# Pre-norm attention and FFN block: the order of loads, weight work and bias sums at the beginning rearranged

**Trace summary.** How to read it: one execution, slowest core, us unless ns; L and a number is a source line. 1 busy time by engine, 2 the same in 40 slices (tenths; PEclk the granted TensorE clock), 3 DMA queues, 4 the chain that set the end, 5 groups by cost and what they waited for, 6 DMA issues and landing times.

```text
span 425.4 us, 9067 instructions
## 1 busy us (share of the span) xinstructions
PE 394.9 (93%) x3022; PEld 359.8 (85%) x3022; DVE 347.7 (82%) x878; ACT 306.0 (72%) x600; POOL 306.1 (72%) x314
## 2 busy tenths in 40 slices
PE   1849699999999999999999999999999999999886
PEld 0636498989899898989899898989899998988785
DVE  3697978888888888888889888888889886886965
ACT  1647859778786969788786969788786869575330
POOL 2165365978788896978787896969787896955542
PEclk9988889999999999999999999999999999999999
DMA  6600002050504032040505031140505020202022
GB/s 210 270 7 2 1 8 93 15 186 2 197 2 194 5 114 85 37 160 0 197 0 197 0 128 69 49 148 0 197 0 197 0 100 2 99 2 96 4 101 99
DMA packets 6230, 34.82 MB, mean 82 GB/s; under 512 B 896, under 2 KB 1856, under 8 KB 2368
## 3 DMA queue, kind: packets, MB, share of 16 engines
q1 hardware_dynamic: 5584, 33.95, 21.0%
q10 hardware_dynamic: 624, 0.59, 0.5%
HBM read 17.76 MB, written 16.78 MB: 81 GB/s over the span
## 4 chain that ended last, share of the span: by engine, by line
PE 85%; DVE 6%; DMA 3%; issue 1%; ACT 1%; SPq 1%; POOL 1%; DVEq 0%; ACTq 0%; POOLq 0%
PE acc L910 43%; PE acc L899 19%; PE stage L861 12%; PE spread L861 7%; PE logit L947 4%; DMA x_tok<-in_L_attn_x_dram 3%; DVE ln_stats L587 1%; DVE u_ch L674 1%; DVE w_sq L647 1%; PE logit L861 1%; DVE u_lo L680 1%; DVE x1t_lo L539 1%; ACT u_hi L410 0%; PE logit L963 0%; DVE x L704 0%
## 5 line engine op out<-in xcount | busy, mean ns | idle before, releaser
L315 POOL TENSOR_TENSOR x<-x,z_scaled 128x512 f32<-128x512 f32 x60 | 78.0, 1315 | 16.2 <-ACT z_scaled L420 16.1
L308 POOL TENSOR_TENSOR u_lo<-u_ch,u_hi 128x1024 fp32r<-128x1024 f32 x29 | 69.8, 2406 | 16.4 <-ACT u_hi L410 16.0
L374 POOL TENSOR_TENSOR x_tok<-x_tok,bias 128x2048 f32<-128x2048 f32 x16 | 73.7, 4605 | 0.0
L392 ACT ACTIVATE x1t_hi<-stage 128x1024 fp32r<-128x1024 f32 x31 | 31.9, 1029 | 43.3 <-PE stage L861 43.3
L441 ACT ACTIVATE xn<-x_tok,ln_rstd 128x256 f32<-128x256 f32 x124 | 53.0, 507 | 6.0 <-POOL ln_rstd L333 6.0
L910 PE MATMUL acc<-wo_hi,u_hi 128*128 128x256 f32 x256 | 54.0, 293 | 2.5 <-DVE u_lo L680 1.5
L320 POOL TENSOR_TENSOR ln_m<-ln_stats 128x8 f32<-128x8 f32 (+1 forms) x33 | 7.0, 212 | 68.4 <-DVE ln_stats L713 41.7
L910 PE MATMUL acc<-wf_hi,x1t_hi 128*128 128x256 f32 x256 | 55.4, 298 | 0.1
L647 DVE SCALAR_TENSOR_TENSOR w_sq<-w_sq,spread 128x1024 f32<-128x1024 f32 x32 | 39.0, 1220 | 20.0 <-PE spread L861 20.0
L333 POOL TENSOR_TENSOR ln_rstd<-ln_var,neg_half 128x8 f32<-128x8 f32 (+1 forms) x33 | 53.3, 1615 | 2.6
L910 PE MATMUL acc<-wo_hi,u_lo 128*128 128x256 f32 x256 | 52.2, 286 | 0.0
(11 more groups left out here) (93 smaller groups left out, 958.3 us busy)
## 6 DMA issues: line engine op xcount, KB each, us to landing
x_tok<-in_L_attn_x_dram SPq DMA_DIRECT2D x15, 1024.0 KB, 5.5
out_dram<-x SPq DMA_DIRECT2D x15, 1024.0 KB, 4.2
x_tok<-in_L_attn_x_dram SPq DMA_DIRECT2D x2, 512.0 KB, 6.2
out_dram<-x SPq DMA_DIRECT2D x2, 512.0 KB, 2.6
raw_q<-in_L_attn_W_qkv_dram ACTq DMA_DIRECT2D x1, 256.0 KB, 5.8
raw_o<-in_L_attn_W_out_dram SPq DMA_DIRECT2D x1, 256.0 KB, 7.8
raw_f<-in_L_ffn_weight_dram ACTq DMA_DIRECT2D x1, 256.0 KB, 8.0
bias<-in_L_attn_b_out_dram SPq DMA_DIRECT2D x1, 128.0 KB
```

What stands on the lines that cost most here:

```text
L308: nc.gpsimd.tensor_tensor(u_lo[:, c], u_ch[:, c], u_hi[:, c].bitcast(F32), ALU.subtract).then_inc(u_lo_ready, 1)
L315: nc.gpsimd.tensor_tensor(x1[:, q, pair], x1[:, q, pair], z_scaled[:, pair], ALU.add).then_inc(out_ready, 1)
L374: nc.gpsimd.tensor_tensor(x_tok[:, slot], x_tok[:, slot], bias[:].unsqueeze(1).to_broadcast([P, TILES, D]), ALU.add).then_inc(biased, 1)
```

**Starting point.**

- time, median of 3 runs: 424.53 us (424.49 to 425.15)
- profiled execution, its own time: 427.08 us
- its span: 425.4 us
- PE busy: 394.9 us (93%), x3022
- PEld busy: 359.8 us (85%)
- DVE busy: 347.7 us (82%)
- ACT busy: 306.0 us (72%)
- POOL busy: 306.1 us (72%)
- mean granted TensorE clock: 0.984 of full
- chain that ended last: PE 85%, DVE 6%, DMA 3%

**Reference program.**

```python
def layernorm(x): return (x - mean(x)) / sqrt(var(x) + 1e-5)

def attn(x, W_qkv, temp, W_out, b_out):          # x: (16, 1024, 256), 16 heads of 16 channels
    w = (x @ W_qkv.T), split into heads -> (B, h, N, d)
    w_normed = w / maximum(sqrt(sum(w * w over N)), 1e-12)
    Pi = softmax(sum(w_normed ** 2 over d) * temp, over heads)
    Pi_n = Pi / (sum(Pi over N) + 1e-8)
    dots = einsum('bhn,bhnd->bhd', Pi_n, w * w)
    out = -(w * Pi) / (1 + dots)
    return out (heads joined) @ W_out.T + b_out

def ffn(x, weight, disha):                        # disha: (64, 256)
    pooled = x.reshape(B, N, 4, 64).sum(axis=-2)
    return x @ weight.T + pooled @ disha

x = x + attn(layernorm(x), ...)
x = x + ffn(layernorm(x), ...)
```

**Patch.** On SP the second batch's load follows directly on the first's, the small loads (temperature, bias) come after it, and the third and fourth batch's loads wait until the one before has landed. The load of `W_out` moves to ACT's queue, where it and the FFN weight wait for the first half of the first batch. The folding of the FFN weight, and the transposes and splits of the FFN and output weights, move behind the first batch's projection on PE, ACT and DVE, and the temperature mask moves back on DVE. On POOL the bias sums of the first three batches come later: the first behind the third batch's rstd, the second and third behind the fourth batch's. The transposed `disha` goes to another bank of PSUM.

```diff
--- before.py
+++ after.py
@@ -263,10 +263,12 @@
 
                         sp.dma_start(x_tok[:, 0, 0:HT], x_dram[0, :, 0:HT]).then_inc(first_loaded, 16)
                         sp.dma_start(x_tok[:, 0, HT:TILES], x_dram[0, :, HT:TILES]).then_inc(x_loaded[0], 16)
-                        sp.dma_start(raw_o[:], w_out.rearrange("(c p) d -> p c d", p=P)).then_inc(o_loaded, 16)
-                        small_loads()
                     else:
+                        if isinstance(b, int) and b in (2, 3):
+                            sp.wait_ge(x_loaded[b - 1], 16)
                         sp.dma_start(x_tok[:, (s + 2) % RING], x_dram[b]).then_inc(x_loaded[(s + 2) % RING], 16)
+                        if isinstance(b, int) and b == 1:
+                            small_loads()
                 if there(i - 2):
                     b = i - 2
                     if isinstance(b, int) and b == B - 1:
@@ -307,6 +309,12 @@
                 reach(pool, u_hi_ready, CH * b + c + 1)
                 nc.gpsimd.tensor_tensor(u_lo[:, c], u_ch[:, c], u_hi[:, c].bitcast(F32),
                                         ALU.subtract).then_inc(u_lo_ready, 1)
+
+            def add_bias(slot):
+
+                nc.gpsimd.tensor_tensor(x_tok[:, slot], x_tok[:, slot],
+                                        bias[:].unsqueeze(1).to_broadcast([P, TILES, D]),
+                                        ALU.add).then_inc(biased, 1)
 
             def result(b, q, k):
 
@@ -361,27 +369,44 @@
                     b = i + 2
                     reach(pool, xn_ready, 2 * (b - 1))
                     reach(pool, stats1_ready, b + 1)
-                    tiles = slice(HT, TILES) if isinstance(b, int) and b == 0 else slice(0, TILES)
-                    half_rstd(b, s % 2, ln1_stats, ln1, ln1_chain, rstd1_ready, tiles)
+                    half_rstd(b, s % 2, ln1_stats, ln1, ln1_chain, rstd1_ready)
                 if sums:
                     result(i - 2, s % 2, 3)
                 if there(i + 1):
 
                     b, slot = i + 1, (s + 1) % RING
-                    if isinstance(b, int) and b == 0:
-                        pool.wait_ge(smalls_loaded, 16 * (CH + 1))
                     reach(pool, xn_ready, 2 * (b + 1))
-                    nc.gpsimd.tensor_tensor(x_tok[:, slot], x_tok[:, slot],
-                                            bias[:].unsqueeze(1).to_broadcast([P, TILES, D]),
-                                            ALU.add).then_inc(biased, 1)
-
-            run_steps(pool, step, FIRST)
+                    add_bias(slot)
+
+            def first_steps():
+
+                half_rstd(0, 0, ln1_stats, ln1, ln1_chain, rstd1_ready, slice(HT, TILES))
+                pool.wait_ge(stats1_ready, 2)
+                half_rstd(1, 1, ln1_stats, ln1, ln1_chain, rstd1_ready)
+                pool.wait_ge(xn_ready, 2)
+                pool.wait_ge(stats1_ready, 3)
+                half_rstd(2, 0, ln1_stats, ln1, ln1_chain, rstd1_ready)
+                pool.wait_ge(smalls_loaded, 16 * (CH + 1))
+                add_bias(0)
+                split_u(0, 0)
+                pool.wait_ge(xn_ready, 4)
+                pool.wait_ge(stats1_ready, 4)
+                half_rstd(3, 1, ln1_stats, ln1, ln1_chain, rstd1_ready)
+                add_bias(1)
+                pool.wait_ge(xn_ready, 6)
+                add_bias(2)
+
+            pool.wait_ge(stats1_ready, 1)
+            first_steps()
+            run_steps(pool, step, 2)
 
         @block.scalar
         def _(act):
             act.dma_start(raw_q[:], w_qkv.rearrange("(c p) d -> p c d", p=P)).then_inc(q_loaded, 16)
             act.dma_start(raw_d[:], disha).then_inc(d_loaded, 16)
+            act.wait_ge(first_loaded, 16)
             act.dma_start(raw_f[:], ffn_weight.rearrange("(c p) d -> p c d", p=P)).then_inc(f_loaded, 16)
+            act.dma_start(raw_o[:], w_out.rearrange("(c p) d -> p c d", p=P)).then_inc(o_loaded, 16)
 
             def weight_hi(n, dst, src, scale=1.0):
                 act.wait_ge(wt_staged, n + 1)
@@ -456,11 +481,11 @@
             normalise(0, 0, 0, 0)
             normalise(0, 0, 0, 1)
             staged_hi(xt_staged, 1, half(xt_hi, 0), xt_hi_ready)
-            weight_hi(1, wf_hi[:], spread[:, 0:512], 2.0)
-            weight_hi(2, wo_hi[:], spread[:, 512:1024])
             staged_hi(xt_staged, 2, half(xt_hi, 1), xt_hi_ready)
             for g in range(GROUPS):
                 save_w(0, 0, g)
+            weight_hi(1, wf_hi[:], spread[:, 0:512], 2.0)
+            weight_hi(2, wo_hi[:], spread[:, 512:1024])
             staged_hi(xt_staged, 3, half(xt_hi, 0), xt_hi_ready)
             save_rows(0)
 
@@ -559,7 +584,7 @@
                 dve.wait_ge(disha_t, 1)
                 dve.wait_ge(f_loaded, 16)
                 folded = raw_f[:].rearrange("p c (q r) -> p c q r", r=R)
-                dt_view = acc[:, 2, 0:CH * R].rearrange("p (c r) -> p c r", r=R)
+                dt_view = spread[:, 512:512 + CH * R].rearrange("p (c r) -> p c r", r=R)
                 for c in range(CH):
                     nc.vector.tensor_tensor(folded[:, c], folded[:, c],
                                             dt_view[:, c].unsqueeze(1).to_broadcast([P, D // R, R]),
@@ -741,23 +766,24 @@
             centre_rows(raw_q, q_mean, q_negmean, q_chain, 0, q_centred)
             for t in range(HT, TILES):
                 first_stats(0, 0, t)
+            weight_lo(0, wq_lo[:], wq_hi[:], acc[:, 0], 2.0)
+            for t in range(HT):
+                first_stats(1, 1, t)
+            staged_lo(xt_hi_ready, 1, half(xt_lo, 0), half(xt_hi, 0), xt_lo_ready)
+            for t in range(HT, TILES):
+                first_stats(1, 1, t)
             fold_weights()
-            weight_lo(0, wq_lo[:], wq_hi[:], acc[:, 0], 2.0)
-            mask_temp()
-            staged_lo(xt_hi_ready, 1, half(xt_lo, 0), half(xt_hi, 0), xt_lo_ready)
-            for t in range(TILES):
-                first_stats(1, 1, t)
             staged_lo(xt_hi_ready, 2, half(xt_lo, 1), half(xt_hi, 1), xt_lo_ready)
-            weight_lo(1, wf_lo[:], wf_hi[:], spread[:, 0:512], 2.0)
-            weight_lo(2, wo_lo[:], wo_hi[:], spread[:, 512:1024])
-
             dve.wait_ge(xt_staged, 1)
             dve.wait_ge(rstd1_ready, 2)
             for t in range(HT):
                 ins = nc.vector.tensor_scalar(xn[:, t], x_tok[:, 1, t], ln1["rstd"][:, 1, t:t + 1], None, ALU.mult)
             ins.then_inc(xn_ready, 1)
+            mask_temp()
             for n in range(4):
                 coefficient_step(0, 0, n)
+            weight_lo(1, wf_lo[:], wf_hi[:], spread[:, 0:512], 2.0)
+            weight_lo(2, wo_lo[:], wo_hi[:], spread[:, 512:1024])
             for t in range(HT):
                 first_stats(2, 2, t)
             staged_lo(xt_hi_ready, 3, half(xt_lo, 0), half(xt_hi, 0), xt_lo_ready)
@@ -978,18 +1004,18 @@
             weight_t(acc[:, 0], raw_q)
             pe.wait_ge(d_loaded, 16)
             for c in range(CH):
-                ins = transpose(acc[:, 2, c * R:(c + 1) * R], raw_d[:, c * P:(c + 1) * P], R)
+                ins = transpose(spread[:, 512 + c * R:512 + (c + 1) * R], raw_d[:, c * P:(c + 1) * P], R)
             ins.then_inc(disha_t, 1)
 
             stage_xn(0, 0, xt_lo_ready, 0)
+            project_w(0, 0)
+            stage_xn(0, 1, xt_lo_ready, 1)
+            for g in range(1, GROUPS):
+                project_w(0, g)
             pe.wait_ge(f_centred, CH)
             weight_t(spread[:, 0:512], raw_f)
             pe.wait_ge(o_loaded, 16)
             weight_t(spread[:, 512:1024], raw_o)
-            project_w(0, 0)
-            stage_xn(0, 1, xt_lo_ready, 1)
-            for g in range(1, GROUPS):
-                project_w(0, g)
             stage_xn(1, 0, xt_lo_ready, 2)
             logit_strips(0, 0)
             project_w(1, 0)
```

**Predicted.** PE, 93% busy, bounds the steady state, but the beginning runs slower. Of 5.9 us gained there some 5.3 remain and should survive into the loop: 424.5 - 5.3 = 419.2 us, range 417.2 to 421.6.

**Effect.** The edit saved 1.1% of the run time.

| | before | after |
|---|---|---|
| time, median | 424.51 us (424.29 to 425.15, 4 runs) | 420.15 us (419.92 to 420.95, 4 runs) |
| ratio | | 0.9892, 95% interval 0.9871 to 0.9914 |
| profiled execution, its own time | 427.08 us | 419.92 us |
| its span | 425.4 us | 418.2 us |
| mean granted TensorE clock | 0.984 | 0.999 |

The account below looks back on a forecast made before the run.

Parts of the forecast that it names:

- What held DVE: Second batch's normalising: POOL's 4.50 us bias sum holds DVE, which takes 5.30 us; about 1.2 us without it.
- The size: Whole kernel: of 5.9 us gained at the beginning some 5.3 remain, from 424.5 to 419.2 us.
- moved weight work: PE ends the first projection near 24.3 us instead of 25.2, then transposes the two weights in about 1.1 us.
- early load: Second batch lands near 12 us instead of 19.16; DVE's waits of 2.90 us for bias and 0.89 for batch end.
- PE's later steps: Second batch's transposes start near 25.4 us instead of 30.39, full clock saves another 0.9; softmax 5.3 us earlier.
- POOL's backlog: Bias sums of batches two and three, 9.2 us, follow the fourth rstd; one 4.6 us sum fits, about 0.8 spare.
- The slower rival: Second batch still lands near 19 us, first projection slips 3 us, POOL delays second-norm rstd: 426 us; slower chance 0.03.

**Why the prediction was right, and which step missed.**

- **What held DVE: right, and it is the main cause.** The prediction took the 4.50 us bias sum on POOL to be what stretched DVE's four normalising instructions to 5.30 us. With the three bias sums put off and nothing else changed, the kernel took 419.31 us, 5.9 less than before (ratio 0.9869, interval 0.9846 to 0.9893), which is the whole of the change's gain and no less; the tiles took 1.14 us. With the first sum put back under the tiles in the changed kernel, they took 4.13 us, PE started the second batch's transposes 1.23 us later, and the time rose to 423.03 us (0.9949 of before, against 0.9892); of the 3.1 us by which the profiled span grew, 1.73 was a lower clock in that execution. The prediction read the 5.30 us as one tile of 0.96 us, 3.47 us with nothing running and three tiles in 0.88; by their durations one tile takes 4509 ns and the others 340: DVE is held until the sum ends, not slowed throughout. The Trainium skill, page "SBUF — State Buffer", section "Who interferes with whom", says that a `tensor_scalar` on VectorE can use the pair of SBUF ports that it shares with GpSimd, and that whichever instruction comes first then keeps the pair for its whole length. The trace agrees: the sum started at 24.89, the first tile at 25.04, and it was released when the sum was over. The sum does not hold everything on DVE: the `xt_lo` subtraction, with an operand in PSUM, took its usual 1.23 us under it.
- **The size: right, but with two errors of opposite sign, and so in part by luck.** The forecast gain was 5.3 us, the measured one 4.36 (ratio 0.9892, interval 0.9871 to 0.9914, so 3.6 to 5.5 us). The bias sums alone gave more than the whole change: PE came to its second set of logit matmuls at 41.64 us with them alone, at 43.07 with the whole change and at 48.21 in before. The moved weight work took more than forecast and the early load gave more.
- **The step that missed: the price of the moved weight work.** The prediction had PE end the first projection near 24.3 us instead of 25.2 and then spend about 1.1 us on the weights' transposes. These took 0.87 us, but the projection ended no sooner than before (the transposes behind it began at 25.09). With the weight work and DVE's order around it put back and all else of the change kept, the kernel took 418.03 us, 3.3 less than the whole change beside it (421.33). About 2.6 us of it is the move itself (PE's second set of logit matmuls at 40.35 us against 42.99); behind that the clock of the two executions differs. Of the 2.6, 1.94 stand at the second batch's transposes (23.93 against 25.87): the last matmuls of the first projection start 1.43 us later, and the weights' transposes follow them. The rows show three places. In before the weights' transposes stood in a wait of PE for ACT; without them PE idled 1.20 us there, and the eight transposes of the first batch's second half took 1.91 us instead of 1.03. DVE's splits of the two weights (0.69 + 0.68 us) had filled its wait for the second batch's rstd, and now stand behind the coefficients, where PE waits 1.11 us for the next `xt_lo`. And PE's weight transposes stand right ahead of the second batch's. What each of the three is worth was not measured apart.
- **The step that was too small: the early load.** The prediction saw that the waits for the bias and the batch would end, but gave the early landing no term of its own. Loading the second batch early, alone, took 423.22 us against 425.19 (0.9956, interval 0.9945 to 0.9967): 2.0 us. DVE's statistics of that batch began 2.19 us sooner (17.00 instead of 19.19): 1.22 of it because the small bias load no longer held the temperature mask and with it the `xt_lo` behind (15.86 instead of 17.08), 0.89 because the batch was there. On top of the late bias sums it still brought 1.3 us (second set of logit matmuls at 40.35 instead of 41.64).
- **PE's later steps: close.** The transposes of the second batch were forecast at 25.4 and came at 25.96; the first softmax, forecast 5.3 us earlier, came 4.95 earlier (36.90 to 31.95).
- **POOL's backlog: right in what matters.** About 0.8 us of slack was expected behind the two late sums (9.22 us; the rows forecast from, 5.55 us idle less a sum of 4.6, give 0.95). POOL was 0.9 us late instead, as the statistics it waits for came 7.2 us sooner and the sums only 5.2. PE's lead over before stayed the same across it, 7.09 and 7.08 us.
- **The granted clock: missing from the forecast, and it spreads all times.** Before its second set of logit matmuls PE waits 2.0 us for DVE in every kernel here (until 48.21 us in before, 43.07 after the change), and in some executions the clock is lower behind that wait. The profiled execution of before ran 50 to 60 us at 0.68, and 24 matmuls took 5.05 us instead of 3.10. The changed kernel itself showed both: 418.2 us of span at a mean clock of 0.999, and 419.6 at 0.989, with 0.71 from 40 to 45 us. What decides it is not shown. The Trainium skill, page "TensorE: Matmul & The Clock Gate", section "What's actually happening", states that a gate lets the array run at full or at half rate, by how busy it has been; the trace agrees, as eight transposes took 1.04 us at a granted clock of 1.00, and 1.97 at 0.50 behind PE's 5.17 us wait in before.
- **The slower rival: not seen.** It needed a second batch that lands near 19 us; it had landed by 11.06. With the loads of the batches back in the old order in the changed kernel the time was 423.92 us, but for another reason: with three batches queued on SP, the issue of one weight load held ACT for 4.19 us. That is still under before (ratio 0.996, interval 0.9943 to 0.9977).

**To carry to other kernels.**

When a short DVE instruction shows a duration close to that of a POOL instruction beside it, look at the minimum and maximum of its group: one held instruction among quick ones is a collision, and moving the POOL work to where DVE does other kinds of work can be worth more than its busy time. Before moving set-up work off a "critical" stretch, look whether it lies in a wait there; here it did, and moving it cost about 2.6 of the gained microseconds. Test the parts of a combined change one at a time: the bias sums and the early load without the weight move made 418.03 us, where all three made 421.33 beside it.

**What the runs showed that was not expected.**

- Issuing a DMA can hold an engine's compute. With the 1 MB loads of three batches queued on SP without waits, one 256 KB load on ACT's queue took 4.19 us to issue (0.49 with the batches loaded one after another), and ACT's table load and all behind it began at 11.57 us instead of 7.53.
- A small load among large ones can be late out of proportion: in before the 128 KB bias was issued at 3.79 us, just ahead of three batches of 1 MB, and by the profile held DVE until 16.81, 13 us, where each of the two 256 KB weights issued before it took about 8 to land. With the batches waiting for each other it was there by 15.01, though issued at 4.55.
- The granted-clock column reads 1.00 from 15 to 22 us of the changed kernel, yet the eight transposes at 18.83 took 1.91 us, about as long as at 0.50 (1.97). In the first 20 us the durations say more than that column.
